# Masked attention's first unit turned before image 1's queries, which move between its weighings

## The edit

On TensorE image 1's two queries (`query2(1, ...)`) no longer end the stage `between`. The first, into bank 4, stands between the first unit's turning of chunk 4 and its weighing of chunk 1; the second, into bank 4 again, stands behind the weighing of chunk 2 and waits until three queries are placed. The first unit turns chunks 0 and 1, waits for image 1's scaled tokens (`ln_h_1`), and then turns chunk 2 into bank 7. ScalarE's `place2(1, ...)` moves along, and its third exponential now stands ahead of `ln_root(4, 1)`. On VectorE the masking of unit 0's last tile and of unit 1's first tile stands ahead of `ln_scale(4, 1)`.

```diff
--- before.py
+++ after.py
@@ -742,7 +742,7 @@
 
                 def turn_keys(u, *js):
 
-                    if u == 0 and js[0] == 0:
+                    if u == 1 and js[0] == 0:
                         pe.wait_ge(s_("q_placed"), nsub * B)
                     for j in js:
                         if j >= 3:
@@ -809,10 +809,17 @@
                     more = u + 1 < len(units)
                     if more:
                         scores2(u + 1, (0, 1))
-                    turn_keys(u, 0, 1, 2)
+                    if u == 0:
+                        turn_keys(u, 0, 1)
+                        pe.wait_ge(S("ln_h_1"), 5)
+                        turn_keys(u, 2)
+                    else:
+                        turn_keys(u, 0, 1, 2)
                     turn_keys(u, 3)
                     weigh(u, 0)
                     turn_keys(u, 4)
+                    if u == 0:
+                        query2(1, 0, 4)
                     weigh(u, 1)
                     if more:
                         scores2(u + 1, (2, 3))
@@ -820,6 +827,9 @@
                         ln_centre(i + 1, 0)
                     for j in range(2, len(chunks)):
                         weigh(u, j)
+                        if u == 0 and j == 2:
+                            pe.wait_ge(s_("q_placed"), 3)
+                            query2(1, 1, 4)
                     step()
                     if units[u][1] == nsub - 1:
                         todo += ending(units[u][0])
@@ -1096,8 +1106,6 @@
                 scores2(0, (2, 3))
                 ln_centre(4, 1)
                 ln_variance(4, 1)
-                query2(1, 0, 4)
-                query2(1, 1, 5)
 
             def experts():
                 arrived(pe, "sw13", "sw2", "ew1", "ew2")
@@ -1503,9 +1511,13 @@
                         weights2(u + 1, 0)
                     copy(u, 3)
                     copy(u, 4)
+                    if u == 0:
+                        place2(1, 0, 4)
                     if more:
                         for t in range(1, TB):
                             weights2(u + 1, t)
+                            if u == 0 and t == 1:
+                                place2(1, 1, 4)
                     step()
                     if s == nsub - 1:
                         todo += [nothing]
@@ -1665,11 +1677,9 @@
                 weights2(0, 1)
                 ln_squares(4, 1)
                 act.preload_act_table_set(ROOTS)
+                weights2(0, 2)
                 ln_root(4, 1)
-                weights2(0, 2)
                 weights2(0, 3)
-                place2(1, 0, 4)
-                place2(1, 1, 5)
 
             def experts():
                 ln_root(5, 1)
@@ -1925,7 +1935,7 @@
 
                 for u, (b, s) in enumerate(units):
                     more = u + 1 < len(units)
-                    if more:
+                    if 0 < u and more:
                         masked2(u + 1, 0)
                     copy(u, 0)
                     if more:
@@ -2263,8 +2273,9 @@
                 masked2(0, 1)
                 mix_add(1, 4)
                 masked2(0, 2)
+                masked2(0, 3)
+                masked2(1, 0)
                 ln_scale(4, 1)
-                masked2(0, 3)
 
             def experts():
                 ln_scale(5, 1)
```

## What the kernel has to compute

```python
x = x + jnp.tanh(g_ffn[1]) * _L1_ffn_ref(_layernorm(x), ...)      # "between" ends with this
# masked attention, H = 16 heads of DH = 8
q, k, v = layernorm(x) @ Wq.T + bq, ctx @ Wk.T + bk, ctx @ Wv.T + bv
scores = einsum('bhqd,bhkd->bhqk', q, k) / sqrt(DH)
attn = softmax(where(mask, scores, NEG))                          # over the 77 keys
x = x + tanh(g_xattn[2]) * (einsum('bhqk,bhkd->bhqd', attn, v) @ Wo.T + bo)
```

## Where the time went without the edit

| | before |
|---|---|
| time, median of 3 (us) | 509.8 (509.76 to 513.5) |
| the profiled execution's own time (us) | 511.58 |
| its span (us) | 509.5 |
| TensorE matmul busy | 451.8 us, 89% |
| VectorE busy | 280.8 us, 55% |
| ScalarE busy | 229.7 us, 45% |
| GpSimd busy | 99.5 us, 20% |
| mean granted TensorE clock | 0.97 |

### Its profile

How to read it: one execution, slowest core, us unless ns; L and a number is a source line. 1 busy time by engine, 2 the same in 40 slices (tenths; PEclk the granted TensorE clock), 3 DMA queues, 4 the chain that set the end, 5 groups by cost and what they waited for, 6 DMA issues and landing times.

```text
span 509.5 us, 6979 instructions
## 1 busy us (share of the span) xinstructions
PE 451.8 (89%) x2688; PEld 255.7 (50%) x2688; DVE 280.8 (55%) x580; ACT 229.7 (45%) x445; POOL 99.5 (20%) x91
## 2 busy tenths in 40 slices
PE   5889999789898887788898998898879979989996
PEld 2344443463783333477544773433445465575563
DVE  1567775344256446478345673544695477457451
ACT  3444564420331464453363335545755454547261
POOL 3000000150601002244100004004155405052200
PEclk9899999889999999699999999999998999999999
DMA  8600000260000000000000002001100101001000
GB/s 349 252 2 1 1 1 1 60 258 0 0 2 1 1 0 0 1 1 2 0 1 1 0 1 83 1 0 22 21 14 8 22 1 23 10 13 22 21 1 22
DMA packets 4594, 15.54 MB, mean 30 GB/s; under 512 B 1361, under 2 KB 1618, under 8 KB 4050
## 3 DMA queue, kind: packets, MB, share of 16 engines
q1 hardware_dynamic: 4562, 15.10, 8.9%
HBM read 12.73 MB, written 0.52 MB: 26 GB/s over the span
## 4 chain that ended last, share of the span: by engine, by line
PE 68%; DVE 18%; ACT 8%; issue 4%; POOL 1%; DMA 1%; SPq 0%; DVEq 0%; ACTq 0%; POOLq 0%
PE PS L509 60%; PE PS L1223 2%; DVE keys L2030 2%; DVE mxd L2339 2%; PE PS L754 2%; DVE mx L1884 1%; DVE wmoe L1877 1%; ACT xc L1435 1%; ACT xc L1436 1%; PE PS L589 1%; DMA cst<-const_dram 1%; DVE yb L2378 1%; ACT wmoe L1725 1%; DVE m L2377 1%; POOL wmoe L2566 1%
## 5 line engine op out<-in xcount | busy, mean ns | idle before, releaser
L509 PE MATMUL PS<-PTB,keys 128*64 128x128 f32 (+4 forms) x416 | 46.1, 401 | 0.1
L1737 ACT COPY PTB<-PS 128x768 f32<-128x768 f32 (+1 forms) x24 | 20.9, 871 | 35.0 <-PE PS L1223 34.6
L2030 DVE TENSOR_REDUCE keys<-PS 128x9 f32<-128x693 f32 x32 | 26.6, 873 | 11.0 <-PE PS L509 11.0
L2584 POOL TENSOR_TENSOR den<-den,cst 128x1024 f32<-128x1024 f32 x7 | 16.9, 2418 | 79.0 <-DMA den<-wmoe 79.0
L509 PE MATMUL PS<-keys,PTB 32*128 32x231 f32 (+2 forms) x384 | 29.7, 349 | 3.0 <-DVE keys L2005 1.6
L2566 POOL TENSOR_TENSOR wmoe<-wmoe,mx 128x616 f32<-128x616 f32 x16 | 19.5, 1216 | 65.1 <-DVE mx L1886 65.1
L509 PEld LDWEIGHTS PS<-PTB,keys 128*64 128x64 f32 (+3 forms) x416 | 22.5, 148 | 17.2 <-issue 14.2
L509 PEld LDWEIGHTS PS<-keys,PTB 32*128 32x128 f32 (+1 forms) x384 | 21.3, 190 | 17.7 <-issue 12.0
L1557 ACT ACTIVATE PT<-PS 116x512 f32<-116x512 f32 (+1 forms) x32 | 17.4, 598 | 23.7 <-PE PS L509 23.7
L509 PE MATMUL PS<-wmoe 64*128 64x512 f32 (+3 forms) x128 | 24.3, 478 | 4.2 <-ACT mask L1725 3.0
L509 PE MATMUL PS<-x,cst 128*128 128x512 f32 x32 | 19.1, 691 | 9.3 <-DMA cst<-const_dram 6.0
(11 more groups left out here) (364 smaller groups left out, 984.0 us busy)
## 6 DMA issues: line engine op xcount, KB each, us to landing
wmoe<-w_dram SPq DMA_DIRECT2D x2, 2048.0 KB, 12.0
den<-wmoe SPq DMA_DIRECT2D x28, 64.0 KB, 2.3
wa<-wa_dram SPq DMA_DIRECT2D x4, 256.0 KB, 6.0
wlate<-ew_dram SPq DMA_DIRECT2D x2, 512.0 KB, 5.3
wd<-wd_dram SPq DMA_DIRECT2D x1, 1024.0 KB, 9.2
wlate<-wm_dram SPq DMA_DIRECT2D x1, 1024.0 KB, 4.7
cst<-const_dram SPq DMA_DIRECT2D x1, 738.0 KB, 7.3
cst<-const_dram SPq DMA_DIRECT2D x1, 670.5 KB, 4.8
```

What stands on the lines that cost most here:

```text
L509: return nc.tensor.matmul(o, l, r, start=start, stop=stop, skip_group_check=True)
L1737: nc.scalar.copy(PTR[n % 2][:, :, 0:width], PS[:, 4:6, 0:width]).then_inc(S("d_turned"), 1)
L2030: last = v.tensor_reduce(mxn[:, 2 * half + t, :].rearrange("p (g r) -> p g r", r=32)[:, :, 12:15], PS[:, 0:NG, t * 256:t * 256 + GK].rearr ...
L2584: g.tensor_tensor(turned, turned, table("ropes"), ALU.mult).then_inc(S("d_roped"), 1)
```

## A guess before measuring

A chain across engines binds, no engine being full. First weighing 4.7 us earlier less 1.0 for a query leaves 3.7; half clock could leave 1.1; likeliest 3.0 off 509.8 gives 506.8 us, range 504.6 to 508.9.

## Measured

The kernel now needs 0.9% less time.

| | before | changed |
|---|---|---|
| median of 20 runs each (us) | 511.32 (509.76 to 513.56) | 506.25 (504.23 to 511.2) |
| ratio | | 0.991, 95% interval 0.989 to 0.993 |
| the profiled execution's own time (us) | 511.58 | 506.66 |
| its span (us) | 509.5 | 504.5 |

The change makes the kernel 0.9% faster. The three runs of before that stood ahead of the prediction had a median of 509.8; over 20 runs it is 511.32, and the gain is 5.07 us of median.

A forecast was written before the change was run, and what follows sets the result against it.

The forecast's parts named there:

- a chain across engines: Where the change acts, around image 1's queries and unit 1's masking: no engine is full and this binds; queries' 3.78 us leave.
- 3.7 us for the new order: Up to unit 1's second-half masking: first weighing 4.7 us earlier, less 1.0 us for one returning query, at full clock.
- a half clock that might last through the first unit: Unit 0's transposes, weighings, scores and query on TensorE: would cost about 2.6 us, leaving a gain of 1.1.
- the first weighing: Behind image 1's scale and eight transposes of about 1.2 us: starts near 210.5 instead of 215.20, 4.7 us earlier.
- the returning query: One of image 1's queries, ahead of the second weighing on TensorE: adds 1.0 us at full clock, 1.9 at half.
- The second: Image 1's other query, behind the scores and beside VectorE's masking: costs nothing.
- A start that is earlier: Unit 1's second-half masking, at 218.40 before: starting it earlier should move the layer's end by as much.
- The scale: Image 1's scale on VectorE, now behind unit 1's first masking: comes to 208.6 instead of 206.88, ends near 209.3.
- The base: Whole kernel before the change: 509.8 us, from which the gain of 3.0 us was taken.
- the prediction's rival: Half clock lasting beyond unit 0 doubles unit 1's TensorE part, 3.2 us: 511.9 us; no separate chance given.

## Afterwards

### Why the prediction was right, and where its sizes were off

**The main cause of the outcome.** In the old order image 1's two queries on TensorE, and beside them the last masking, subtraction and exponential of the first unit on the other engines, all had to be over before the first unit's turning. The new order takes both chains from there. From the end of image 1's residual add to the masking for the second half of unit 1 (called the stretch below) the kernel took 17.09 us before and 11.30 us changed. Of these 5.79 us, 4.72 are the order: at the full clock the old order takes 16.02 us, a sum put together from an execution with dummy matmuls in TensorE's idle gaps and one without, and the new order took 11.30 in two executions. The remaining 1.07 us is the half clock, which the kernel before had in this stretch and the changed kernel had not.

The order's 4.72 us need both halves. With the queries alone put back, and dummy matmuls to keep the clock full, the stretch took 14.72 us. So the place of the masking and exponentials is worth 1.30 us by itself, and the queries' place, with the turning that it lets run ahead of the scale, 3.42 us once the other is done. Taken the other way round the shares differ: the queries' place by itself is worth about 1.5 us or less, an estimate from an execution in which the half clock came back.

**What bounds the stretch.** The prediction named a chain across engines, with TensorE's queries in it. That held, but it was half of the picture. Before, TensorE's turning waited for ScalarE's placing of the last query, which ended (212.51 us) just as TensorE's own scores did (212.64). With dummy matmuls in the idle gaps, and so at the full clock, TensorE had its scores at 209.3 and stood still until 211.5 for the exponential and the placings. So neither half of the change brings much to the whole time: with the queries alone put back the kernel took 513.19 us, ratio 1.003 (0.9997 to 1.006), and with the masking and exponentials alone put back 510.58, ratio 0.997 (0.9945 to 0.9998), for 0.991 with both.

**The term of the sum that was off: the half clock.** The prediction counted 3.7 us for the new order with the clock full from the scale on, took part of it back for a half clock that might last through the first unit, and named 3.0 us. The stretch gave 5.79. The prediction had left the centring, the variance and the first scores at the half clock, as they were before (1.32, 2.07 and 1.30 us). In the changed execution they ran at the full one, 1.12, 1.12 and 0.81, which is 1.64 us. So the first weighing started 7.35 us behind the add and not 9.2, where it was 13.89 before. From there to the masking the returning query added 0.75 us and not the 1.0 counted. The whole stretch had a mean granted clock of 1.00 for 0.70 before. In these two executions the order did not keep the clock up: before, it fell some 0.9 us behind the add's end, and the first moved instruction, a masking, starts only 1.65 us behind it (205.04). So this part belongs to the execution; what the order gives with the clock full on both sides is 16.02 - 11.30 = 4.72 us.

**The terms that were right.** One query in the path was put at 1.0 us and took 1.02. The second was said to cost nothing behind the scores, and the same masking one unit on followed 10.38 us later (225.07 behind 214.69), as it had 10.37 before (228.77 behind 218.40). A start that is earlier was said to move the layer's end by as much, and from that masking to the experts' sigmoid there were 44.29 and 44.30 us. The scale was said to end 1.7 us later behind the masking of unit 1, and it ended as far behind the add as before (6.22 us for 6.26), because the centring, the variance and the scores ahead of it were shorter by the 1.64 us of the clock.

**The base.** The prediction took its 3.0 us from 509.8, the median of three runs; with 20 runs it is 511.32. The gain was 5.07 us instead of 3.0 and the base was 1.5 us too low, and these two errors nearly cancel in 506.8 against 506.25. The mechanism and direction were right, the closeness of the number was partly luck.

**How much of the gain is the clock's.** The 5.07 us between the medians are not all the order's. The changed kernel's 20 runs had a median of the mean granted clock of 0.976, the 48 later runs of the kernel before, beside which the experiments ran, 0.972. At a mean of 0.972 nine of those 48 took 510.50 to 511.37 us and four of the changed kernel's 508.06 to 509.20; at 0.975 and 0.976 nine took 508.93 to 510.59 and seven 506.06 to 506.79. By the medians that is 2.1 and 3.6 us. With the same dummy matmuls in both orders it is about 4 us. A mean over the whole kernel does not say where the half clock lay, and in the old order part of it lay in this stretch, where it cost little; whether the new order also leads to less half clock is not shown.

**The other side.** A half clock that lasts through the first unit and beyond it would have made the kernel slower, by the prediction's rival: 3.2 us for unit 1. It did not come in the profiled execution of the changed kernel. It came in an execution of the old order with dummy matmuls. There the first unit's way from the turning to the masking took 9.11 us for 5.83, 3.28 more, and the same masking one unit on followed after 13.32 us for 10.37, 2.95 more. So the price was real, and the case did not occur in the changed kernel's profiled execution; one of its 20 runs did take 511.2 us, at a mean clock of 0.965, and where its half clock lay is not known.

### What to carry to other kernels

When a stage has to wait for a late product, list all the chains that hang on it and take every one that does not need it from behind it; moving one alone shows little while a parallel chain of the same length stays. The price of a slow stretch is what the release of the next step moves, not the sum of its longer pieces: in the old order 3.5 us of longer TensorE pieces cost 1.07 us. Compare orders over one fixed stretch at the same granted clock before comparing totals, and take the base from many runs.

### What the runs showed of the hardware

The granted clock fell to its lower level (0.50, which is 1.2 of 2.4 GHz) in another place from kernel to kernel. In the kernel before it fell at about 202.2 us (0.58 granted from 202 to 203), during the centring, ahead of which TensorE had stood still for 2.07 us; it came back at about 212.4 (0.80 from 212 to 213). In the kernel before with dummy matmuls in TensorE's gaps it fell at about 212.4 us (0.59 from 212 to 214), during the turning, ahead of which TensorE had stood still for 2.22 us, and that is a worse place, as the costs below show. Over all runs the filled gaps raised the mean granted clock (median 0.970, in 29 runs beside it without dummy matmuls, to 0.976) and not the speed (511.83 us for 511.62).

The gap alone does not decide it. TensorE stood still for the same 2.07 us ahead of the centring in four profiled kernels that are alike up to there. In two the clock fell at about the centring (the kernel before, and the one with the masking and exponentials put back, whose centring began at 204.31: 0.50 from 204.2 to 206). In two it stayed full there (the changed kernel, 1.00 over its whole stretch, and the one with the queries put back, whose fall came at about 207.7, 0.84 from 207 to 208).

What a half clock costs depends on the work under it. In the old order 17.1 us at a mean of 0.70 hold 10.3 us of it, and they cost 1.07 us; on the turning and weighings 9.1 us at 0.55 hold 8.2 us of it, and they cost 3.28 (9.11 less 5.83). The first figure is the turning's start, 11.26 us behind the add for 10.19 with dummy matmuls in the idle gaps. The Trainium skill's page "TensorE: Matmul & The Clock Gate", section "HAM oscillation — how this bites in real kernels", counts half of the throttled time as the penalty. By that rule these would cost 5.1 and 4.1 us, an estimate; the traces stay below it in both cases, far below in the first, where TensorE was idle or off the path for a part of it.
